# Row sums of attention: merging added pairs of probability tiles by accumulating DMAs

## The chip, the cores and the metric

The kernel runs on one core of a Trainium2 chip, as one program. The metric is the device time of one execution in microseconds (us); lower is better. The median of three runs of the kernel before is 3506.79 us (3504.61 to 3517.21).

## What is computed

A layer norm, then causal self-attention (16 heads of 32, 4 sequences of 2048 tokens, width 512) and a gated feed-forward part, both added to the input. All is float32. The part that matters here is the softmax of the attention:

```python
x = L0_attn_x                      # (4, 2048, 512)
xn = _layernorm(x, axis=-1)
# attention: H = 16 heads, HEAD_DIM = 32
scores = jnp.einsum('bhqd,bhkd->bhqk', q, k)
scores = jnp.where(causal, scores, -jnp.inf)
attn = jax.nn.softmax(scores / np.sqrt(HEAD_DIM), axis=-1)
ctx = jnp.einsum('bhqk,bhkd->bhqd', attn, v)
# ...
x = x + attention(xn) + ffn(xn)
```

The kernel doesn't divide the probabilities. It weighs the values with the raw exponentials, sums the exponentials of every query on the side, and multiplies the result by the reciprocal of the sum.

## The kernel before

Three stages run one after the other: `project_and_ffn`, `attention` and `project_out`. Only `attention` is touched.

Attention works on 16 groups: a group is one sequence and four heads. Its queries come in four blocks of 512, called units j = 0 to 3 here. Unit j meets 4(j+1) key tiles of 128 keys, so a group has 4 + 8 + 12 + 16 = 40 steps and the stage 640 steps. Step x handles one key tile kt of a unit for four heads:

- TensorE computes the transposed scores of the four heads (`scores`, line 887; on the last four tiles of a unit also the causal mask by a small matmul, line 893). Between them it computes chunks of plain scores for later units (`entry`, line 873), of which VectorE takes the maximum (`take`, lines 820 and 825); TensorE can be three chunks ahead of VectorE. The table `PLACES` spreads these chunks over the steps.
- ScalarE writes the exponentials into one of seven buffers `probs` of 128 x 2048 float32 (`exponentials`, line 770).
- TensorE weighs the values of step x-1 with the exponentials (`weigh`, into `o_ps`).
- GpSimd adds tiles together (`add_tile`, line 749), and TensorE sums the added tile over its keys with a matrix of ones (`total`, into `s_ps`). Both `weigh` and `total` record their matmuls at line 901, in `side_by_side`.

Which tiles are added is the table `SEG`. A unit's tiles go in pairs, and the last pair takes the last four tiles with it: unit 0 is one segment of four tiles; unit 1 is [0,1] and [2..7]; unit 2 is [0,1], [2,3], [4,5] and [6..11]; unit 3 is five pairs and [10..15]. That is 13 segments in a group. A segment is summed on its first buffer `SUM_AT` = 3 steps after its last tile: 13 sums in a group, each four matmuls that the profile shows as eight.

At the end of a unit ScalarE copies `o_ps` and `s_ps` out, VectorE takes reciprocals of the sum in four pieces (line 848, 5, 7, 8 and 9 steps after the unit's last step), GpSimd multiplies (line 760), and SyncE stores the block. SyncE's queue also loads keys and values for the group after the next while the last unit runs (line 664), and queries at the end of each unit (line 656).

The order on each engine is fixed by the loops over x. The buffer of each step (`BUF`) and who held it before (`HELD_BY`) come from a planner that takes the buffer whose planned release (`until`) is earliest; ScalarE waits for that holder's last reader.

Of the kernel before, what the change touches and what calls it, by code (L numbers as in the profile page):

```python
# [8 lines left out]
ALU = mybir.AluOpType  # L9
# [500 lines left out]
def attention(nc, q_hi, q_lo, k_hi, k_lo, v_all, ctx_t):  # L510
# [62 lines left out]
    def unit_ended(x):  # L573
        if not 0 <= x < NX_STEP:
            return None
        g, j, kt, n = step(x)
        return g * NB + j if kt == STEPS[j] - 1 else None
# [7 lines left out]
    SEG_OF = {x: s for s, seg in enumerate(SEG) for x in seg}  # L585
    ADD_OF = {}
    for x in range(NX_STEP):
        if x != SEG[SEG_OF[x]][0]:
            ADD_OF[x] = len(ADD_OF)
    SUM_AT = 3  # L590
    BUF, HELD_BY, until = [], [], [(0, None)] * NPR
    for x in range(NX_STEP):
        slot = min(range(NPR), key=lambda s: until[s][0])
        seg = SEG[SEG_OF[x]]
        BUF.append(slot)
        HELD_BY.append(until[slot][1])
        until[slot] = (seg[-1] + SUM_AT + 1 if x == seg[0] else x + 3, x)

    END = NX_STEP + NORM_AT + 2

    with ExitStack() as ctx:
# [3 lines left out]
        def sem(name):  # L605
            return ctx.enter_context(nc.semaphore(name))
# [34 lines left out]
        ex_done = sem("probs_done")  # L641
        pv_done = sem("pv_done")
        tile_added = sem("tile_added")
        sm_done = sem("sum_done")
        o_cp = sem("o_copied")
        s_cp = sem("s_copied")
# [3 lines left out]
        with nc.Block() as block:  # L650
# [67 lines left out]
            def _(pool):  # L718
# [20 lines left out]
                def add_tile(x):  # L739
# [6 lines left out]
                    else:  # L746
# [2 lines left out]
                    nc.gpsimd.tensor_tensor(acc[:, :, col:], acc[:, :, col:], tile[:, :, col:], ALU.add)\  # L749
                        .then_inc(tile_added, 1)  # L750

                for x in range(END):
                    if x in ADD_OF:
                        add_tile(x)
                    u = unit_ended(x - NORM_AT)
                    if u is not None:
                        pool.wait_ge(rc_done, (u + 1) * TT)
                        if u >= 2:
                            pool.wait_ge(o_st[u % 2], u // 2 * 16)
                        nc.gpsimd.tensor_tensor(o_n[u % 2][:], o_sb[u % 2][:], s_sb[u % 2][:], ALU.mult)\  # L760
                            .then_inc(on_done, 1)

            @block.scalar
            def _(act):
                def exponentials(x, heads):
                    g, j, kt, n = step(x)
                    col = max(kt - j * TT, 0) * P
                    for h in heads:
                        act.wait_ge(qk_done, x * HG + h + 1)
                        nc.scalar.activation(pr[BUF[x]][:, h, col:], sT[(x * HG + h) % NS][:, col:],  # L770
                                             ACT.Exp, scale=SCALE).then_inc(ex_done, 1)

                for x in range(NX_STEP + 4):
                    if x < NX_STEP:
                        before = HELD_BY[x]
                        if before in ADD_OF:

                            act.wait_ge(tile_added, ADD_OF[before] + 1)
                            act.wait_ge(pv_done, before + 1)
                        elif before is not None:  # L780

                            act.wait_ge(sm_done, SEG_OF[before] + 1)
                        exponentials(x, (0, 1))

                    u = unit_ended(x - 1)
                    if u is not None:
                        if u >= 2:
                            act.wait_ge(on_done, u - 1)
                        act.wait_ge(pv_done, x)
                        nc.scalar.activation(o_sb[u % 2][:], o_ps[:], ACT.Copy).then_inc(o_cp, 1)  # L790
                    if x < NX_STEP:
                        exponentials(x, (2, 3))
                    u = unit_ended(x - 3)
                    if u is not None:
                        act.wait_ge(sm_done, SEG_OF[x - 3] + 1)
                        nc.scalar.activation(s_sb[u % 2][:], s_ps[:], ACT.Copy).then_inc(s_cp, 1)  # L796

            @block.vector
# [52 lines left out]
            def _(pe):  # L851
# [62 lines left out]
                def total(s):  # L914
                    seg = SEG[s]
                    g, j, kt, n = step(seg[0])
                    if kt == 0 and s > 0:
                        pe.wait_ge(s_cp, g * NB + j)

                    pe.wait_ge(tile_added, ADD_OF[seg[-1]] + 1)  # L920
                    side_by_side(s_ps, seg[0], [ones[:]] * HG, kt == 0, unit_ended(seg[-1]) is not None)\
                        .then_inc(sm_done, 1)

# [3 lines left out]
                for x in range(NX_STEP + 4):  # L927
                    for h in range(HG):
                        if x < NX_STEP:
                            scores(x, h)  # L930
                            for e in PLACES[x * HG + h]:
                                entry(e)
                        if h == 1:
                            if 1 <= x < NX_STEP + 1:
                                weigh(x - 1)
                            s = SEG_OF.get(x - SUM_AT)
                            if s is not None and SEG[s][-1] == x - SUM_AT:
                                total(s)


# [177 lines left out]
```

## Time and profile before

| | us |
|---|---|
| median of 3 runs | 3506.79 |
| the profiled execution, its own time | 3502.68 |
| span of the profile | 3501.0 |
| one group of attention, once the stage runs evenly | 130.40 |
| its units 0, 1, 2, 3 | 12.90, 25.99, 37.96, 53.55 |

The profile gives for each engine how long it was busy, and for each group of instructions the mean duration and the idle time just before it with what ended it. Busy times of matmuls overlap each other, since they are pipelined; the step from one start to the next tells what a matmul costs in a full row of them. The first group of attention, the two other stages and the last group differ from the even ones; fourteen groups between them repeat within 0.3 us.

### The profile page before, as it was taken

The page shows a single profiled execution, that of the slowest core. Times are in us where ns is not written, and L with a number is a line of the kernel's source. Part 1 is how long each engine was busy: PE and PEld are TensorE (multiplying, and loading weights), DVE is VectorE, ACT ScalarE, POOL GpSimd, SP SyncE. Part 2 cuts the span into 40 slices and gives each one's busy share as a digit, 9 for nine tenths or more (in the row PEclk, how much of TensorE's full clock was granted, in tenths as well). Part 3 has the DMA queues.
Part 4 walks back from the last instruction along what each step waited for, and adds up shares of the span by engine and source line. Part 5 has one row for each costly group of instructions (what it writes and reads, how often), then busy time and mean ns, then how long its engine had stood idle before and what let it go on. Part 6 is the DMA issues. An engine that isn't in the chain of part 4 may idle for free. (4 is left out here: it accounts for less than half of the span.)

```text
span 3501.0 us, 51040 instructions
## 1 busy us (share of the span) xinstructions
PE 3396.4 (97%) x18640; PEld 2095.0 (60%) x18640; DVE 2300.8 (66%) x4925; ACT 1734.1 (50%) x3363; POOL 1951.9 (56%) x709
## 2 busy tenths in 40 slices
PE   7999999999999799999999999999999999999699
PEld 6887887887887344544554554554554554554287
DVE  6554555555455687787787787787787787786122
ACT  4333333333333156666666666666666666666421
POOL 1212121211122377787787777777787787787743
PEclk9999999999999699999999999999999999999899
DMA  5343234333423723313313313313313313300277
GB/s 159 109 136 94 85 118 130 91 90 117 128 88 94 145 54 73 80 43 73 82 40 73 82 40 73 82 40 73 83 40 73 83 40 73 82 19 10 81 264 253
DMA packets 219739, 314.50 MB, mean 90 GB/s; under 512 B 17632, under 2 KB 84192, under 8 KB 219488
## 3 DMA queue, kind: packets, MB, share of 16 engines
q1 hardware_dynamic: 211040, 294.46, 31.6%
q10 hardware_dynamic: 8448, 16.78, 1.3%
q8 instruction: 147, 2.41, 0.3%
q14 instruction: 104, 0.85, 0.1%
HBM read 176.43 MB, written 134.22 MB: 89 GB/s over the span
## 5 line engine op out<-in xcount | busy, mean ns | idle before, releaser
L749 POOL TENSOR_TENSOR probs<-probs 128x2048 f32<-128x2048 f32 (+3 forms) x432 | 1556.6, 3605 | 507.5 <-ACT probs L770 484.6
L770 ACT ACTIVATE probs<-scores_t 128x512 f32<-128x512 f32 (+3 forms) x2560 | 1229.3, 535 | 858.6 <-PE scores_t L887 449.2
L820 DVE TENSOR_REDUCE m_part<-scores 128x1 f32<-128x512 f32 x1536 | 953.5, 681 | 210.0 <-PE scores L873 206.0
L873 PE MATMUL scores<-k_stack,q_stack 96*128 96x512 f32 (+2 forms) x2560 | 1035.6, 409 | 34.8 <-DMA v_group<-v_all 18.6
L887 PE MATMUL scores_t<-q_stack,k_stack 97*128 97x512 f32 (+2 forms) x2560 | 1005.1, 398 | 10.8 <-ACT probs L770 6.0
L887 PEld LDWEIGHTS scores_t<-q_stack,k_stack 97*128 97x128 f32 x2560 | 484.8, 190 | 538.9 <-ACT probs L770 271.5
L825 DVE CUSTOM_DVE_ANT_0 junk<-scores,tri 128x128 f32<-128x128 f32 (+3 forms) x1024 | 466.1, 488 | 224.4 <-PE scores L873 208.5
L901 PE MATMUL o_ps<-probs,v_group 128*32 128x512 f32 (+3 forms) x5120 | 600.9, 541 | 0.4 <-ACT probs L770 0.4
L873 PEld LDWEIGHTS scores<-k_stack,q_stack 96*128 96x128 f32 x2560 | 502.0, 197 | 116.3 <-DVE m_part L820 42.4
L210 POOL TENSOR_TENSOR x_block<-x_block,bias 128x512 f32<-128x512 f32 x68 | 137.6, 2051 | 625.6 <-DVE xn L328 625.6
L464 PE MATMUL ring<-a_hi,w_hi 128*128 128x512 f32 x768 | 305.0, 397 | 7.1 <-DVE f_out L438 3.0
L464 PE MATMUL ring<-a_lo,w_hi 128*128 128x512 f32 x768 | 304.0, 396 | 0.0
L464 PE MATMUL ring<-a_hi,w_lo 128*128 128x512 f32 x768 | 303.9, 396 | 0.0
L848 DVE RECIPROCAL s_sb<-s_sb 128x128 f32<-128x128 f32 x256 | 238.2, 938 | 70.6 <-ACT s_sb L796 70.6
L264 ACT ACTIVATE st_hi<-ring 128x512 fp32r<-128x512 f32 x128 | 76.2, 599 | 347.2 <-PE ring L464 342.5
L221 POOL TENSOR_TENSOR f_out<-f_out,x_block 128x512 f32<-128x512 f32 x64 | 82.0, 1294 | 290.2 <-DVE f_out L438 289.9
L893 PE MATMUL scores_t<-tri_b,ident_b 128*128 128x128 bf16 x1024 | 237.6, 232 | 0.0
L901 PE MATMUL s_ps<-probs,ones 128*32 128x512 f32 x1664 | 217.5, 594 | 8.3 <-POOL probs L749 8.3
L464 PE MATMUL ring<-w_hi,b_hi 128*128 128x512 f32 x512 | 206.8, 404 | 2.1 <-DVE st_lo L355 2.1
L464 PE MATMUL ring<-w_hi,b_lo 128*128 128x512 f32 x512 | 202.4, 395 | 0.0
L464 PE MATMUL ring<-w_lo,b_hi 128*128 128x512 f32 x512 | 202.3, 395 | 0.0
L901 PEld LDWEIGHTS o_ps<-probs,v_group 128*32 128x32 f32 x5120 | 100.7, 108 | 164.4 <-issue 96.9
(86 smaller groups left out, 3290.4 us busy)
## 6 DMA issues: line engine op xcount, KB each, us to landing
q_stack<-q_hi SPq DMA_DIRECT2D x128, 256.0 KB, 4.5
k_stack<-k_hi SPq DMA_DIRECT2D x128, 256.0 KB, 6.2
x_block<-in_x SPq DMA_DIRECT2D x17, 1024.0 KB, 6.5
q_hi<-st_hi SPq DMA_DIRECT2D x64, 256.0 KB, 2.6
q_lo<-st_lo SPq DMA_DIRECT2D x64, 256.0 KB, 3.3
k_hi<-st_hi SPq DMA_DIRECT2D x64, 256.0 KB, 3.5
k_lo<-st_lo SPq DMA_DIRECT2D x64, 256.0 KB, 4.3
v_all<-v_st SPq DMA_DIRECT2D x64, 256.0 KB, 2.3
```

Of the source, the lines that this page charges most:

```text
L210: nc.gpsimd.tensor_tensor(buf[:, t, :], buf[:, t, :], bias[:], ALU.add).then_inc(res_done, 1)
L221: nc.gpsimd.tensor_tensor(f_out[c % 2][:], f_out[c % 2][:], xb[blk % 2][:, t, :], ALU.add).then_inc(part_done, 1)
L464: last = nc.tensor.matmul(out[:], lhs, rhs, start=(k == 0), stop=(k == len(pairs) - 1))
L749: nc.gpsimd.tensor_tensor(acc[:, :, col:], acc[:, :, col:], tile[:, :, col:], ALU.add)\
L770: nc.scalar.activation(pr[BUF[x]][:, h, col:], sT[(x * HG + h) % NS][:, col:], ACT.Exp, scale=SCALE).then_inc(ex_done, 1)
L820: nc.vector.tensor_reduce(dst, mx[s][:], AX_X, ALU.max).then_inc(mx_freed, 1)
L825: nc.vector.tensor_tensor_reduce(out=junk[s][:, 0:w], in0=mx[s][:, 0:w], in1=tri[:, BLK - w:BLK], scale=1.0, scalar=MASKED, op0=ALU.add, o ...
L848: nc.vector.reciprocal(sums, sums).then_inc(rc_done, 1)
L873: nc.tensor.matmul(dst[:, 0:w], qs[(g * NB + j) % NQ][0:QK_ROWS, h, r * P:(r + 1) * P], ks[g % 2][0:QK_ROWS, h, c * BLK:c * BLK + w], star ...
L887: last = nc.tensor.matmul(dst[:, col:], ks[g % 2][0:QK_ROWS + 1, h, kt * P:(kt + 1) * P], qs[(g * NB + j) % NQ][0:QK_ROWS + 1, h, col:], s ...
L893: last = nc.tensor.matmul(dst[:, d:d + P], ident_b[:], tri_b[:], start=False, stop=True, skip_group_check=True)
L901: done = nc.tensor.matmul(dst[h * HD:(h + 1) * HD, col:], lhs[h], pr[BUF[x]][:, h, col:], start=first, stop=last)
```

## The change

Pairs that are neither a unit's first nor part of its last segment are no longer summed by TensorE. There are two in unit 2 and four in unit 3, six in a group, 96 in all. When such a pair has been added, GpSimd issues a DMA that adds the pair's buffer (1 MiB) into the buffer of the unit's first pair (`merge`, with `accum_op=ALU.add`). The first pair is summed once, after the last merge. A group has seven sums in place of 13.

- The merge of a segment whose last tile is e stands in GpSimd's order two steps later, ahead of the addition of that step. It waits for the addition, and for the transfer before it (`merged`), since all go into the same buffer.
- The unit's first pair is summed at the last merged pair's e + 5: at the step kt = 10 of unit 2 and kt = 14 of unit 3 (before, at kt = 4). TensorE's `total` then also waits for `merged`.
- A merged pair's buffer is held to e + 5, the first pair's to its sum. ScalarE waits for `merged` where it writes over a merged pair. Counted from the planner's tables, a buffer is taken again at least 3 steps after its planned release before, and at least 1 step after.
- Sums are numbered in their new order (`SUM_NO`), for those who wait for them.

```diff
-    SUM_AT = 3
+    SUM_AT, MERGE_AT, MERGE_STEPS = 3, 2, 3
+    INTO, MERGE_OF, SUM_STEP = {}, {}, {}
+    for s, seg in enumerate(SEG):
+        g, j, kt, n = step(seg[0])
+        if kt == 0:
+            base = s
+        if kt > 0 and len(seg) == 2:
+            INTO[s], MERGE_OF[s] = base, len(MERGE_OF)
+            SUM_STEP[base] = seg[-1] + MERGE_AT + MERGE_STEPS
+        else:
+            SUM_STEP[s] = seg[-1] + SUM_AT
...
-        until[slot] = (seg[-1] + SUM_AT + 1 if x == seg[0] else x + 3, x)
+        if x != SEG[s][0]:
+            free = x + 3
+        elif s in INTO:
+            free = SEG[s][-1] + MERGE_AT + MERGE_STEPS
+        else:
+            free = SUM_STEP[s] + 1
+        until[slot] = (free, x)
...
+                def merge(s):
+                    pool.wait_ge(tile_added, ADD_OF[SEG[s][-1]] + 1)
+                    if MERGE_OF[s]:
+                        pool.wait_ge(merged, MERGE_OF[s] * 16)
+                    nc.gpsimd.dma_start(pr[BUF[SEG[INTO[s]][0]]][:].rearrange("p h q -> p (h q)"),
+                                        pr[BUF[SEG[s][0]]][:].rearrange("p h q -> p (h q)"),
+                                        accum_op=ALU.add).then_inc(merged, 16)
+
                 for x in range(END):
+                    s = SEG_OF.get(x - MERGE_AT)
+                    if s in INTO and SEG[s][-1] == x - MERGE_AT:
+                        merge(s)
                     if x in ADD_OF:
                         add_tile(x)
...
+                        elif before is not None and SEG_OF[before] in INTO:
+
+                            act.wait_ge(merged, (MERGE_OF[SEG_OF[before]] + 1) * 16)
+                            act.wait_ge(pv_done, before + 1)
...
                     pe.wait_ge(tile_added, ADD_OF[seg[-1]] + 1)
+                    if s in LAST_MERGE:
+                        pe.wait_ge(merged, (LAST_MERGE[s] + 1) * 16)
...
-                            s = SEG_OF.get(x - SUM_AT)
-                            if s is not None and SEG[s][-1] == x - SUM_AT:
+                            for s in SUMS_AT.get(x, []):
                                 total(s)
```

GpSimd's order from the end of unit 2 to the last segment of unit 3 of the first group, before; L749 are the additions, L760 the multiplication for a unit that ended ten steps earlier:

```order
L760 TENSOR_TENSOR o_norm<-o_sb,s_sb 128x512
L749 TENSOR_TENSOR probs<-probs 128x4x256
L749 TENSOR_TENSOR probs<-probs 128x4x128
L749 TENSOR_TENSOR probs<-probs 128x2048 x5
L760 TENSOR_TENSOR o_norm<-o_sb,s_sb 128x512
L749 TENSOR_TENSOR probs<-probs 128x2048 x2
```

The same place after; L779 are the merges, the additions are now L772 and the multiplication L794:

```order
L794 TENSOR_TENSOR o_norm<-o_sb,s_sb 128x512
L772 TENSOR_TENSOR probs<-probs 128x4x256
L772 TENSOR_TENSOR probs<-probs 128x4x128
L772 TENSOR_TENSOR probs<-probs 128x2048 x2
L779 DMA probs<-probs 128x2048
L772 TENSOR_TENSOR probs<-probs 128x2048
L779 DMA probs<-probs 128x2048
L772 TENSOR_TENSOR probs<-probs 128x2048
L779 DMA probs<-probs 128x2048
L772 TENSOR_TENSOR probs<-probs 128x2048
L794 TENSOR_TENSOR o_norm<-o_sb,s_sb 128x512
L779 DMA probs<-probs 128x2048
```

Each merge stands between the addition that completes its pair and the addition of the next tiles; all later additions are queued behind it.

TensorE in unit 3 of the first group, one full step and the sum that follows, before:

```order
L901 MATMUL o_ps<-probs,v_group 32x512 x4
L887 MATMUL scores_t<-q_stack,k_stack 128x512
L873 MATMUL scores<-k_stack,q_stack 128x512
L887 MATMUL scores_t<-q_stack,k_stack 128x512
L873 MATMUL scores<-k_stack,q_stack 128x512
L887 MATMUL scores_t<-q_stack,k_stack 128x512
L873 MATMUL scores<-k_stack,q_stack 128x512
L887 MATMUL scores_t<-q_stack,k_stack 128x512
L873 MATMUL scores<-k_stack,q_stack 128x512
L901 MATMUL o_ps<-probs,v_group 32x512 x4
L901 MATMUL s_ps<-probs,ones 32x512 x4
```

TensorE in the same unit after, around its step kt = 14, where the sum of the first pair now stands (lines moved: 925 and 931 are the scores and their mask, 911 the chunks, 939 `side_by_side`):

```order
L925 MATMUL scores_t<-q_stack,k_stack 128x256
L931 MATMUL scores_t<-tri_b,ident_b 128x128
L911 MATMUL scores<-k_stack,q_stack 128x384
L939 MATMUL o_ps<-probs,v_group 32x384 x4
L939 MATMUL s_ps<-probs,ones 32x512 x4
L925 MATMUL scores_t<-q_stack,k_stack 128x256
L931 MATMUL scores_t<-tri_b,ident_b 128x128
L911 MATMUL scores<-k_stack,q_stack 128x512
```

Between the unit's first steps and this place no `s_ps` row is left but the one of the unit before; the scores, chunks and weighings keep their order.

## Rows read from the trace of the kernel before

**Rows 1.** The page: busy time, share of span, instructions.
```profile
PE 3396.4 (97%) x18640; PEld 2095.0 (60%) x18640; DVE 2300.8 (66%) x4925; ACT 1734.1 (50%) x3363; POOL 1951.9 (56%) x709
L901 PE MATMUL s_ps<-probs,ones 128*32 128x512 f32 x1664 | 217.5, 594 | 8.3 <-POOL probs L749 8.3
```

**Rows 2.** TensorE's waits from 800 to 3240: us in total, times, longest.
```profile
PE scores L873 <- DMA v_group<-v_all: 18.6, 1, 18.6
PE scores L873 <- DVE m_part L820: 11.4, 36, 0.5
PE scores_t L887 <- ACT probs L770: 3.2, 16, 0.2
```

**Rows 3.** Windows, units 0 to 3 of one group: window, length, busy, clock, DMA share, GB/s.
```profile
1994.21:2007.11 12.90, 12.52 (x84) 6.51 (x83) 10.81 (x18) 7.77 (x19) 8.37 (x4) 1.00 0.54 116
2007.11:2033.10 25.99, 25.48 (x161) 12.88 (x161) 22.75 (x56) 15.54 (x35) 20.62 (x6) 1.00 0.14 39
2033.10:2071.06 37.96, 37.96 (x243) 19.53 (x242) 28.89 (x88) 23.99 (x50) 31.21 (x11) 1.00 0.10 26
2071.06:2124.61 53.55, 53.55 (x329) 26.65 (x328) 41.33 (x89) 33.01 (x68) 42.01 (x13) 1.00 0.41 94
sum 130.40, PE 129.51 PEld 65.57 DVE 103.78 ACT 80.30 POOL 102.21; mean PE 32.38 PEld 16.39 DVE 25.95 ACT 20.08 POOL 25.55
```

**Rows 4.** Timeline of TensorE, unit 3: start, duration, instruction; two steps.
```profile
2099.27 1.06 PE L901 MATMUL o_ps<-probs,v_group 128*32 128x512 f32 x8
2100.27 0.50 PE L887 MATMUL scores_t<-q_stack,k_stack 97*128 97x512 f32 x1
...
2102.35 1.06 PE L901 MATMUL o_ps<-probs,v_group 128*32 128x512 f32 x8
2103.24 1.04 PE L901 MATMUL s_ps<-probs,ones 128*32 128x512 f32 x8
2104.21 0.50 PE L887 MATMUL scores_t<-q_stack,k_stack 97*128 97x512 f32 x1
```

**Rows 5.** Timeline of VectorE, unit 3: maxima of four chunks, one reciprocal.
```profile
2086.80 2.48 DVE L820 TENSOR_REDUCE m_part<-scores 128x1 f32<-128x512 f32 x4 [0.16 <-PE scores L873]
2089.20 0.94 DVE L848 RECIPROCAL s_sb<-s_sb 128x128 f32<-128x128 f32 x1
```

**Rows 6.** Timeline of SyncE's queue in unit 3: loads of keys.
```profile
2082.24 0.30 SPq L664 DMA_DIRECT2D k_stack<-k_hi  x1
...
2107.82 0.34 SPq L679 DMA_DIRECT2D ctx_t<-o_norm  x1
2108.21 0.43 SPq L664 DMA_DIRECT2D k_stack<-k_hi  x1
```

**Rows 7.** Timeline of GpSimd, unit 3, its first four whole pairs.
```profile
2080.74 4.58 POOL L749 TENSOR_TENSOR probs<-probs 128x2048 f32<-128x2048 f32 x1 [2.16 <-ACT probs L770]
2087.72 4.58 POOL L749 TENSOR_TENSOR probs<-probs 128x2048 f32<-128x2048 f32 x1 [2.40 <-ACT probs L770]
2094.98 4.58 POOL L749 TENSOR_TENSOR probs<-probs 128x2048 f32<-128x2048 f32 x1 [2.68 <-ACT probs L770]
2101.97 4.59 POOL L749 TENSOR_TENSOR probs<-probs 128x2048 f32<-128x2048 f32 x1 [2.42 <-ACT probs L770]
```

**Rows 8.** Timeline of TensorE, unit 3, weighing of kt = 13 and what follows.
```profile
2115.98 0.85 PE L901 MATMUL o_ps<-probs,v_group 128*32 128x384 f32 x8
2116.76 0.39 PE L887 MATMUL scores_t<-q_stack,k_stack 97*128 97x256 f32 x1
```

**Rows 9.** Timeline of GpSimd, unit 2: addition of the pair [2,3].
```profile
2042.79 4.60 POOL L749 TENSOR_TENSOR probs<-probs 128x2048 f32<-128x2048 f32 x1 [1.17 <-ACT probs L770]
```

**Rows 10.** Timeline of TensorE, unit 2, weighing of kt = 9 and what follows.
```profile
2063.41 0.85 PE L901 MATMUL o_ps<-probs,v_group 128*32 128x384 f32 x8
2064.19 0.38 PE L887 MATMUL scores_t<-q_stack,k_stack 97*128 97x256 f32 x1
```

**Rows 11.** DMA issues of the whole kernel: count, KB each, median us to landing.
```profile
part<-f_out SPq DMA_DIRECT2D x64, 256.0 KB, 2.0
res<-part SPq DMA_DIRECT2D x16, 1024.0 KB, 6.1
wo_raw<-in_w SPq DMA_DIRECT2D x4, 256.0 KB, 3.7
k_stack<-k_hi SPq DMA_DIRECT2D x128, 256.0 KB, 6.2
```

**Rows 12.** DMA from 3305 to 3320: GB/s moved in 40 slices.
```profile
GB/s 148 0 0 0 0 0 22 169 257 344 333 366 279 175 218 279 257 224 268 240 191 339 371 355 311 355 388 399 388 404 399 421 410 399 415 399 393 377 393 366
```

**Rows 13.** Windows at the start of attention; the clock is third from the end.
```profile
1180.00:1190.00 10.00, 10.00 (x33) 5.67 (x32) 8.29 (x14) 3.37 (x6) 0.00 (x0) 0.50 0.00 0
1195.00:1200.00 5.00, 4.73 (x24) 2.34 (x24) 4.74 (x9) 1.37 (x4) 2.84 (x2) 1.00 0.11 25
```

More of the change, by code:

```diff
@@ L589, in attention @@
             ADD_OF[x] = len(ADD_OF)
-    SUM_AT = 3
+    SUM_AT, MERGE_AT, MERGE_STEPS = 3, 2, 3
[9 more added lines that the diff above has]
+            SUM_STEP[s] = seg[-1] + SUM_AT
+    SUM_NO = {s: n for n, s in enumerate(sorted(SUM_STEP, key=lambda s: (SUM_STEP[s], s)))}
+    SUMS_AT = {}
+    for s in SUM_NO:
+        SUMS_AT.setdefault(SUM_STEP[s], []).append(s)
+    LAST_MERGE = {base: MERGE_OF[s] for s, base in INTO.items()}
     BUF, HELD_BY, until = [], [], [(0, None)] * NPR
@@ L593, in attention @@
         slot = min(range(NPR), key=lambda s: until[s][0])
-        seg = SEG[SEG_OF[x]]
+        s = SEG_OF[x]
         BUF.append(slot)
         HELD_BY.append(until[slot][1])
-        until[slot] = (seg[-1] + SUM_AT + 1 if x == seg[0] else x + 3, x)
+        if x != SEG[s][0]:
[5 more added lines that the diff above has]
+        until[slot] = (free, x)
     END = NX_STEP + NORM_AT + 2
@@ L643, in attention @@
         tile_added = sem("tile_added")
+        merged = sem("pair_merged")
         sm_done = sem("sum_done")
@@ L779, in _ @@
                             act.wait_ge(pv_done, before + 1)
+                        elif before is not None and SEG_OF[before] in INTO:
+                            act.wait_ge(merged, (MERGE_OF[SEG_OF[before]] + 1) * 16)
+                            act.wait_ge(pv_done, before + 1)
                         elif before is not None:
-                            act.wait_ge(sm_done, SEG_OF[before] + 1)
+                            act.wait_ge(sm_done, SUM_NO[SEG_OF[before]] + 1)
                         exponentials(x, (0, 1))
@@ L794, in _ @@
                     if u is not None:
-                        act.wait_ge(sm_done, SEG_OF[x - 3] + 1)
+                        act.wait_ge(sm_done, SUM_NO[SEG_OF[x - 3]] + 1)
                         nc.scalar.activation(s_sb[u % 2][:], s_ps[:], ACT.Copy).then_inc(s_cp, 1)
```

## The prediction

> **What bounds the kernel now.** The page comes first: TensorE is busy for 97% of the span, every other engine for 66% or less [rows 1]. Busy matmuls overlap, so I read TensorE's waits next. Over 2440 us of mostly attention they come to some 40 us, and half of that is one load at the stage's start [rows 2]. Then the windows: an even group of attention takes 130.4 us, TensorE is busy for 129.5 of them, VectorE for 103.8 and GpSimd for 102.2 [rows 3]. So in attention whatever leaves TensorE shortens the time, until another engine or a transfer is late. GpSimd is the one to watch: in unit 3 it is busy for 42.0 of 53.55 us [rows 3].
>
> **What the removed sums are worth.** In unit 3 a step without a sum goes from 2099.27 to 2102.35, 3.08 us; the next, with one, from 2102.35 to the start of the next weighing at 2106.26, 3.91 us. Closer: 1.00 us from a weighing to the next scores without a sum, 1.86 us with one [rows 4]. A sum costs 0.86 us of TensorE's path. Six fewer in a group are 5.2 us, and 16 groups give 82.6 us. The count fits the page: 1664 records now are 13 sums x 16 groups x 8 records [rows 1], and 896 would be left.
>
> **What VectorE takes back.** A step with four full chunks costs VectorE 2.48 us, and 0.94 us more where a reciprocal falls, 3.42 us in all [rows 5], against 3.08 us of TensorE without a sum. The reciprocals stand at kt = 4, 6, 7 and 8. At kt = 4, 6 and 8 of units 2 and 3 a sum goes, so six steps of a group turn from 3.9 us, where VectorE fits, to 3.08 us, where it is 0.34 us short. That bounds this cost by 0 (TensorE three chunks ahead hides it) and 2.0 us in a group. I take 1.0, the middle, since the lead of three chunks is partly used up already by the waits in rows 2.
>
> **What the merges cost GpSimd.** Issuing a DMA from GpSimd's queue does not occur in this trace. The nearest rows are issues on SyncE's queue, 0.30 to 0.43 us each [rows 6]. From below I take 0, from above 3 us (two thirds of an addition; no row excludes it). In unit 3 two steps without sums last 6.16 us and hold one addition of 4.58 us [rows 4, 7], so 1.6 us are free for an issue. Up to there it costs nothing; I take about 1 us, hidden.
>
> **What the chain of transfers costs.** This is the term that decides. Every merge waits for the one before, and TensorE's sum of the first pair waits for the last. So the wait is a race between N transfers in a row and the steps from the first merge to the sum.
> - Unit 3, N = 4: the first merge can be issued when the second pair has been added, at 2080.74 + 4.58 = 2085.3 [rows 7]. The sum will stand behind the weighing of kt = 13, now at 2115.98 and followed by scores at 2116.76 [rows 8]. That is 31.5 us, of which four removed sums take 3.4. The window is 28.1 us, or 7.0 us for each transfer.
> - Unit 2, N = 2: from 2042.79 + 4.60 = 2047.4 [rows 9] to 2064.2 [rows 10], less two sums, is 15.1 us, or 7.5 us each.
> Call L the time from one merge's issue to its landing. Beyond 7.0 us TensorE waits 4L - 28.1 us in unit 3, and beyond 7.5 us also 2L - 15.1 us in unit 2. During such a wait nothing else fills TensorE: the next scores are queued behind the sum, then ScalarE and VectorE run dry. GpSimd meanwhile stands at the next merge with the additions of the next pair behind it.
>
> What is L? No row shows an accumulating transfer. 1 MiB from HBM lands 6.1 us after its issue; 256 KB land in 3.7 us from HBM and in 2.0 us where the source is SBUF [rows 11]. The first and second of these give 2.4 us for 768 KB, so 3.2 us for each further MiB. An accumulation reads 1 MiB of source and 1 MiB of destination and writes 1 MiB. Lowest bound: 3.9 us, the fixed part of the small store (2.0 us less 0.6 us for its bytes at 421 GB/s, the highest rate seen [rows 12]) and 2.5 us for 1 MiB at that rate, as if the second read were free. Highest: 12.2 us, two whole passes of 6.1. Between them: 6.1 + 3.2 = 9.3 us, one pass and the bytes of a second. I take 9.3, because the loads get in the way too: a MiB of keys starts at 2082.2, beside the first merge, and two more from 2108.2, beside the last, and under such load 256 KB take 6.2 us to land [rows 6, 11].
>
> With L = 9.3 TensorE waits 37.2 - 28.1 = 9.1 us in unit 3 and 18.6 - 15.1 = 3.5 us in unit 2.
>
> ScalarE's reuse of buffers comes later: the third merge would land at 2085.3 + 27.9 = 2113.2, and its buffer is taken for kt = 14, behind the step of the waiting sum. It adds nothing that the sum's wait does not already hold. SyncE's queue moves past no wait of its own.
>
> **The sum.** For a group: -5.2 (sums) + 1.0 (VectorE) + 9.1 + 3.5 (chain) = +8.4 us. Times 16, +134 us. The profiled execution took 3502.7 us, 4 us under the median, so the forecast is **3637 us**, 3.8% slower.
>
> **Rivals.**
> - **The transfers keep up** (L up to 7.0 us): -5.2 + 1.0 = -4.2 us a group, -67 us, **3436 us**; with VectorE's cost at zero 3420. For it: the last part of the kernel moves up to 421 GB/s [rows 12], at which two MiB read take 5.0 us, and with the 1.4 us fixed part of an SBUF store that is 6.4. Against it: the loads at the first and last merge of unit 3 [rows 6] use up the 0.6 us left. Chance 0.30.
> The Trainium skill, "DMA: Bandwidth & Descriptors", section "Anatomy of one DMA", puts a GpSimd DMA at 2.0 us plus its bytes at 436 GB/s, and "Collectives: The Full Stack", section "The bandwidth ceiling: the fold count and why AG ≠ RS ≠ AR", says that a reduce costs two source reads and not the arithmetic. An estimate from the two is 2.0 + 2 x 2.4 = 6.8 us, just inside the window, and the time of this rival; no run here shows it yet.
> - **The gain is eaten up** (L of about 7.5 to 8 us, or 2.5 us to issue): with L = 7.7, 2.7 + 0.3 - 4.2 = -1.2 us a group, **3484 us**; with L = 8.0, 3.9 + 0.9 - 4.2 = +0.6 us, 3512 us. If the issue takes 2.5 us, GpSimd is 0.9 us late at each of six merges, which is as much as a sum, and nothing is gained even with fast transfers. Within 0.5% (3489 to 3524) I give 0.12.
> - **The DMA's adding is slow** (L of 12.2 us and more): 20.7 + 9.3 - 4.2 = 25.8 us a group, +413 us, **3915 us**. TensorE would then stand 20 us in each unit 3, and its clock could fall: after the 18.6 us wait at the stage's start it ran at 0.50, 1.2 GHz, and was back at 1.00 by 1195 [rows 2, 13]. Chance of 12.2 or more 0.15; between 8.2 and 12.2, the forecast's own case, 0.43.
> - **The change does less than it says**: the order of instructions shows the six sums gone from each group and six DMAs on GpSimd, so this is worth nothing.
>
> **How the numbers follow.** The forecast's case and the slow one are one mechanism with two sizes of L: slower by over 0.5% has 0.43 + 0.15 = 0.58, faster 0.30, within 0.5% 0.12. Half a per cent, 17 us, is about what a measurement of this kernel can tell from no change. The likeliest case's own range, L from 8.2 to 12.2, is 3531 to 3915. Because the faster case holds 0.30, the range goes down to 3420, and up to 3930: it leaves out the tail beyond L = 12.3 only.
>
> **What would show it.** After the change, the group of `total` in unit 2 and unit 3 has waits on a DMA `probs<-probs`: about 9 and 3.5 us long, once each in a group, some 200 us in total. The DMA issues of `probs<-probs` land 9 us after issue, 96 of them. `s_ps` has 896 records. A group lasts 139 us in place of 130.4, units 0 and 1 unchanged, unit 3 at 53.55 - 3.4 + 9.1 = 59 us. If GpSimd's additions show idle time that ends with `probs<-probs` of a DMA but TensorE shows none, the transfers kept up. If TensorE's waits at `s_ps` end with a GpSimd addition, the issue is what costs. The forecast is wrong if an accumulation runs at the rate of a copy, since all of the loss hangs on 2 us of L in 9.

## The result, and the profile after

The changed kernel takes 3724.65 us (median of 4 runs, 3714.2 to 3750.75) against 3507.92 us for the kernel before on the same chip: 217 us slower, a ratio of 1.062 with a 95% interval of 1.0565 to 1.0674. The forecast was 3637 us, 3.8% slower, with a range of 3420 to 3930. The execution whose profile is read below took 3733.09 us.

The page of the changed kernel, the lines that answer to [rows 1] and [rows 11]. TensorE's share has fallen from 97 to 93%, though it has 96 sums less; its granted clock, the row of tenths, no longer stays at 9 through the stage.

```profile
PE 3462.5 (93%) x17872; PEld 2125.2 (57%) x17872; DVE 2304.3 (62%) x4925; ACT 1739.4 (47%) x3363; POOL 2033.1 (54%) x805
PEclk9999999999997989989889889888899998898799
L939 PE MATMUL s_ps<-probs,ones 128*32 128x512 f32 x896 | 136.1, 682 | 165.0 <-DMA probs<-probs 160.0
probs<-probs POOLq DMA_DIRECT2D x96, 1024.0 KB, 7.3
```

The sums are 896 records, as counted. What ends TensorE's idle time ahead of them is the DMA `probs<-probs`, which lands 7.3 us after its issue in the median, counted over all 96.

TensorE's waits from 1100 to 3500 in the changed kernel (us in total, times, longest), the view of [rows 2]:

```profile
PE s_ps L939 <- DMA probs<-probs: 154.6, 31, 12.4
PE scores L911 <- DMA v_group<-v_all: 18.2, 1, 18.2
PE scores L911 <- DVE m_part L858: 11.2, 35, 0.5
```

The timeline of GpSimd in unit 3 of one group of the changed kernel, the view of [rows 7]: start, duration, instruction, idle time before it and what ended it.

```profile
2183.57 4.59 POOL L772 TENSOR_TENSOR probs<-probs 128x2048 f32<-128x2048 f32 x1 [1.30 <-ACT probs L804]
2188.45 0.87 POOL L779 DMA_DIRECT2D probs<-probs  x1 [0.30 <-POOL probs L772]
2189.72 4.58 POOL L772 TENSOR_TENSOR probs<-probs 128x2048 f32<-128x2048 f32 x1 [0.40 <-ACT probs L804]
2197.80 0.88 POOL L779 DMA_DIRECT2D probs<-probs  x1 [3.50 <-PE o_ps L939]
2198.41 4.89 POOL L772 TENSOR_TENSOR probs<-probs 128x2048 f32<-128x2048 f32 x1
2205.33 0.88 POOL L779 DMA_DIRECT2D probs<-probs  x1 [2.03 <-DMA probs<-probs]
...
2212.84 0.88 POOL L779 DMA_DIRECT2D probs<-probs  x1 [0.79 <-PE o_ps L939]
```

The four merges are issued 9.35, 7.53 and 7.51 us apart: each leaves when the one before has landed, with GpSimd standing idle ahead of it. Two of these waits are put down to `o_ps`, which had long been done; the instruction waits for the addition and the last merge, and only the merge was late. The two merges in the middle landed after 7.0 us, and the next was issued half a microsecond later; the first, beside 1 MiB of loads, landed after 8.8 us, and the last, beside 2 MiB of them, after 10.9 us.

TensorE at the same place, four rows of its timeline:

```profile
2214.72 0.85 PE L939 MATMUL o_ps<-probs,v_group 128*32 128x384 f32 x8
2223.85 1.94 PE L939 MATMUL s_ps<-probs,ones 128*32 128x512 f32 x8 [8.28 <-DMA probs<-probs]
2226.19 0.78 PE L911 MATMUL scores<-k_stack,q_stack 96*128 96x512 f32 x1
...
2242.45 0.48 PE L911 MATMUL scores<-k_stack,q_stack 96*128 96x512 f32 x1
```

The sum waits 8.3 us. Then it takes 1.94 us where a sum took 1.04 [rows 4], and a chunk of scores 0.78 us until shortly before 2242. The windows there (columns as in [rows 3]; the clock is third from the end) say why:

```profile
2215.00:2224.00 9.00, 0.72 (x12) 0.18 (x8) 0.61 (x4) 0.00 (x0) 8.71 (x3) 0.64 1.03 235
2224.00:2240.00 16.00, 16.00 (x64) 7.72 (x64) 7.89 (x17) 5.84 (x13) 6.14 (x3) 0.50 0.63 137
2245.00:2255.00 10.00, 9.62 (x65) 5.18 (x58) 8.35 (x14) 5.79 (x14) 5.36 (x3) 1.00 0.18 44
```

During the wait the clock falls to 0.50, 1.2 GHz, and it stays there for 16 us of full work after it. Before the change this stretch ran at 1.00. From the weighing of kt = 13 to that of kt = 1 of the next group took 11.8 us before (2115.98 to 2127.82) and takes 29.1 us now (2214.72 to 2243.82). The 17.3 us more are the moved sum, 0.9, the wait, 8.3, and what is left over, about 8, which I put down to the low clock: half of the 16 us at half the clock.

Windows of the whole unit 2 and unit 3 with the group's end, the changed kernel; they answer to the last two units of [rows 3]:

```profile
2135.86:2173.57 37.71, 36.60 (x227) 18.95 (x227) 28.75 (x88) 23.95 (x50) 32.04 (x12) 1.00 0.37 82
2173.57:2239.85 66.28, 57.82 (x297) 28.60 (x296) 42.21 (x90) 33.57 (x68) 47.52 (x18) 0.83 0.68 152
```

A group now takes 136.6 to 154.1 us (the second to the fifteenth, called the fourteen even groups below; from the starts of the weighings), 144 in the middle, against 130.4. Units differ from group to group: unit 3 takes 60.6 to 69.1 us, unit 2 mostly 37 to 39 but 40 in one group and 45 in two, unit 0 12.9 to 17.3. Of the three shortest groups (136.6 to 139.6 us), two are ones in which the low clock lasted only 3.7 to 3.8 us beyond a wait of 8.4 and 9.1 us; in the third the wait was 3.7 us. In the others 17.5 to 25.5 us of low clock followed the wait of unit 3, except once, after the longest wait of all, 12.4 us, where it was 3.8. So the length of the wait alone does not set the price.

### The profile page after: what moved, and what is told of

It is laid out like the page before. It is cut to its first block and busy times, and to the rows that moved or that the text cites. A ratio compares the mean times of both kernels' runs of the same rounds, so it can differ in the third digit from the quotient of the medians.

```text
span 3731.3 us, 49695 instructions
## 1 busy us (share of the span) xinstructions
PE 3462.5 (93%) x17872; PEld 2125.2 (57%) x17872; DVE 2304.3 (62%) x4925; ACT 1739.4 (47%) x3363; POOL 2033.1 (54%) x805
## 3 DMA queue, kind: packets, MB, share of 16 engines
q1 hardware_dynamic: 211040, 294.46, 29.6%
## 5 line engine op out<-in xcount | busy, mean ns | idle before, releaser
L772 POOL TENSOR_TENSOR probs<-probs 128x2048 f32<-128x2048 f32 (+3 forms) x432 | 1572.0, 3640 | 495.0 <-ACT probs L804 475.8
L911 PE MATMUL scores<-k_stack,q_stack 96*128 96x512 f32 (+2 forms) x2560 | 1094.9, 432 | 34.9 <-DMA v_group<-v_all 18.2
L925 PE MATMUL scores_t<-q_stack,k_stack 97*128 97x512 f32 (+2 forms) x2560 | 1045.9, 414 | 14.6 <-ACT probs L804 8.4
L925 PEld LDWEIGHTS scores_t<-q_stack,k_stack 97*128 97x128 f32 x2560 | 513.3, 201 | 586.9 <-ACT probs L804 346.7
L939 PE MATMUL o_ps<-probs,v_group 128*32 128x512 f32 (+3 forms) x5120 | 626.3, 563 | 0.4 <-ACT probs L804 0.4
L911 PEld LDWEIGHTS scores<-k_stack,q_stack 96*128 96x128 f32 x2560 | 531.9, 208 | 125.4 <-DVE m_part L858 54.2
L939 PE MATMUL s_ps<-probs,ones 128*32 128x512 f32 x896 | 136.1, 682 | 165.0 <-DMA probs<-probs 160.0
L931 PE MATMUL scores_t<-tri_b,ident_b 128*128 128x128 bf16 x1024 | 256.9, 251 | 0.0
L931 PEld LDWEIGHTS scores_t<-tri_b,ident_b 128*128 128x128 bf16 x1024 | 109.6, 107 | 168.9 <-issue 130.1
```

The source lines that it names most:

```text
L911: nc.tensor.matmul(dst[:, 0:w], qs[(g * NB + j) % NQ][0:QK_ROWS, h, r * P:(r + 1) * P], ks[g % 2][0:QK_ROWS, h, c * BLK:c * BLK + w], star ...
L925: last = nc.tensor.matmul(dst[:, col:], ks[g % 2][0:QK_ROWS + 1, h, kt * P:(kt + 1) * P], qs[(g * NB + j) % NQ][0:QK_ROWS + 1, h, col:], s ...
L931: last = nc.tensor.matmul(dst[:, d:d + P], ident_b[:], tri_b[:], start=False, stop=True, skip_group_check=True)
L939: done = nc.tensor.matmul(dst[h * HD:(h + 1) * HD, col:], lhs[h], pr[BUF[x]][:, h, col:], start=first, stop=last)
```

## The experiments

Twelve kernels ran. The theory at the start (A): TensorE waits because transfers in a row outlast the steps given to them, and half of the loss is the clock that falls in the wait. Rivals: GpSimd is held up by issuing and by standing before merges (B), and the loads beside the merges are what makes them long.

**Filling the wait (e1_fill).**

```diff
+                    if s in LAST_MERGE and j == 3:
+                        for _ in range(FILL):      # FILL = 9
+                            for h in range(HG):
+                                nc.tensor.matmul(s_ps[h * HD:(h + 1) * HD, :], ones[:], tri[:], start=True, stop=True)
                     if s in LAST_MERGE:
                         pe.wait_ge(merged, (LAST_MERGE[s] + 1) * 16)
```

> The changed kernel, with TensorE kept busy while it would wait: nine rounds of four matmuls of a constant tile (9 x 0.86 = 7.7 us) stand ahead of the wait for the last merge in unit 3; their output is overwritten. Theory A (the wait of 8.3 us itself is half of the loss, and the fall of TensorE's clock behind it the other half): the clock stays at 1.00 in unit 3, the wait shrinks to under 1 us, and a group falls from 143.7 to about 135.5 us, so 3724 - 16 x 8.2 = about 3595 us. Rival B (the clock is only a symptom and the loss sits in the waits and in late additions of GpSimd): the time stays at 3724, within 15 us.

Measured: 3655.78 us (3647.9 to 3664.09), 69 us below the changed kernel. That is half of what A expected, but far outside B. Its waits at `s_ps` are left with 43.0 us in 28 places, up to 5.5 us long. In ten of the fourteen even groups unit 3 took 58 to 60 us; in four it still took 66 to 71 us, and those four are the ones in which the clock fell. Two neighbouring groups show this most plainly. In one TensorE waited 1.77 us at the sum and kept its clock, in the next it waited 1.67 us and the clock fell to 0.50 for 17 us. Their units 3 (columns as in [rows 3]):

```profile
2691.96:2752.02 60.06, 58.20 (x369) 27.77 (x368) 40.87 (x89) 33.14 (x68) 47.65 (x18) 1.00 0.70 153
2828.01:2893.93 65.92, 64.16 (x369) 30.60 (x368) 42.20 (x90) 33.70 (x68) 47.64 (x18) 0.90 0.70 153
```

With the same count of matmuls and almost the same wait, the low clock costs 5.9 us here, and another 1.7 us in the unit 0 that follows (14.59 us for 12.91). Filling unit 3 for 7.7 us did not cover every wait, and unit 2 was not filled at all. So I made the test sharper at the end (e9_fill_all).

**A quarter of the bytes (e2_quarter).** Only the first head's 512 columns of each merge are moved.

```diff
-                    nc.gpsimd.dma_start(pr[BUF[SEG[INTO[s]][0]]][:].rearrange("p h q -> p (h q)"),
-                                        pr[BUF[SEG[s][0]]][:].rearrange("p h q -> p (h q)"),
+                    nc.gpsimd.dma_start(pr[BUF[SEG[INTO[s]][0]]][:, 0, :],
+                                        pr[BUF[SEG[s][0]]][:, 0, :],
```

> The changed kernel, but each merge moves one head's 256 KB in place of 1 MiB, so the merged pairs are left out of three of four heads' sums. All issues, waits and the order stay. Theory A (the time from issue to landing, four in a row, is what makes TensorE late): landings of some 3 us, no wait at the sum, clock 1.00, and only the gain of 4.75 us a group is left: about 3507 - 76 = 3431 us. Rival B (GpSimd is held up by issuing and by the order, whatever the size): over 3507 us still. Rival C (issue costs GpSimd some 0.9 us, and a second wait, at GpSimd's additions, takes the place of the first): between 3450 and 3507.

Measured: 3441.75 us, ratio 0.9814 (0.9791 to 0.9836). Same 96 issues, same waits in the code, same order: the whole loss goes, and the gain of the removed sums shows. It is 11 us above A's figure, since only the fourteen even groups gain 4.8 us each, and the rest of the program nothing. Rival B as I had put it, issuing and order whatever the size, falls.

**Copying in place of adding (e3_copy).** `accum_op=ALU.add` is left out of the transfer, so the merged pairs are missing from the sums.

> The changed kernel, but the 96 transfers of 1 MiB copy in place of adding, so the addition of merged pairs is left out. Theory A1 (the second read of an accumulation is what makes it long): a copy lands about 2.5 to 3 us earlier, at 4.5 to 5 us in the median, the chain of four fits its 27 us, and the time is about 3431 us. Rival A2 (the path from GpSimd's queue has a long fixed part, and reading twice costs little): landing stays at 6.5 us or more, and the time at over 3600.

Measured: 3440.99 us, ratio 0.9812 (0.9787 to 0.9836), a landing of 4.7 us. From the DMA issues of the two kernels, the quarter first:

```profile
probs<-probs POOLq DMA_DIRECT2D x96, 256.0 KB, 3.4
```

```profile
probs<-probs POOLq DMA_DIRECT2D x96, 1024.0 KB, 4.7
```

With the same megabyte, adding costs 2.6 us more than copying (7.3 against 4.7), which is 1 MiB at 403 GB/s, close to the 421 GB/s of [rows 12]. So the addition's price is what a second read would cost, as theory A1 had it; these two runs cannot tell a second read from arithmetic that takes as long. An even group of this kernel lasts 125.6 us: the removed sums are worth 4.8 us a group net of all else, and the whole program is 65 us faster. The Trainium skill says the same of the two reads ("Collectives: The Full Stack", section "The bandwidth ceiling: the fold count and why AG ≠ RS ≠ AR": a reduce is slow because it needs two source reads, not because of the add), and this pair of runs agrees with it in size.

**The first pair's sum later in unit 3 (e4_sum_late3).**

```diff
-            base = s
+            base, base_x = s, seg[0]
...
-            SUM_STEP[base] = seg[-1] + MERGE_AT + MERGE_STEPS
+            SUM_STEP[base] = (base_x + STEPS[j] - 1 + SUM_AT if j == 3 else seg[-1] + MERGE_AT + MERGE_STEPS)
```

> The whole computation; in unit 3 the sum of the first pair stands four steps later, beside the unit's last sum, in place of at kt = 14. Nothing else changes. Theory A (a race between four transfers in a row, 35.4 us, and a window of 27 us): the window grows by four steps, some 12 us, to 39 us, the wait in unit 3 and the low clock behind it are gone; unit 2 keeps its wait of 1 to 3 us. A group of 127 to 129 us, 3455 to 3485 us in all, faster than before the change. Rival B (GpSimd is late, since it stands in front of each merge): its late additions now stop ScalarE at the buffers and TensorE at the last sum, and the time stays above 3600.

Measured: 3581.36 us, ratio 1.0206 (1.0185 to 1.0227). Both expectations missed: 143 us better than the changed kernel, but still slower than before. The wait at the sum went, and another took its place. ScalarE's timeline in this kernel, at the first step of a group:

```profile
2167.20 0.61 ACT L804 ACTIVATE probs<-scores_t 128x128 f32<-128x128 f32 x3 [1.91 <-POOL probs L772]
...
2172.35 1.09 ACT L804 ACTIVATE probs<-scores_t 128x512 f32<-128x512 f32 x2 [4.05 <-DMA probs<-probs]
```

The buffer that step 0 of the next group writes is that of the fourth merged pair, whose transfer has not landed; a little earlier the last segment's additions are late as well. With seven buffers, giving TensorE more time ran into the buffers, and the clock still fell: TensorE worked for 141 us at 0.50 in the even groups.

**The loads away from unit 3 (e5_loads_late).** The loads of keys and values for the group after the next come 12 steps later.

```diff
-                    if 3 <= x < NX_STEP + 3:
-                        g, j, kt, n = step(x - 3)
+                    if 3 <= x - LATER < NX_STEP + 3:
+                        g, j, kt, n = step(x - LATER - 3)
...
-                            sp.wait_ge(pv_done, x - 2)
+                            sp.wait_ge(pv_done, x - 2 if x <= NX_STEP else NX_STEP)
```

> The changed kernel, with the four loads of keys and values of a group issued 12 steps later, after unit 3 and its merges. Theory A (the loads lengthen the first and the last merge of unit 3, to 9.3 and 10.7 us against 7.5 us of the two between): all four land after 7.5 us, the chain shrinks from 35 to 30 us, the wait from 8.3 to about 3 us, and the clock falls rarely. A group of 129 to 131 us, 3495 to 3530 us in all. Rival D (an accumulation beside loads is no slower; the first and last are long for another reason): 3724, within 20 us.

Measured: 3711.74 us (3692.6 to 3715.78), hardly better. The first two merges of unit 3 are now 7.5 to 7.9 us apart (in one group 9.1), where they were mostly 9.4 to 10.2, so the loads did make the first one long. The chain and the wait came out as A had them: in an even group the four merges have landed 29.6 to 31.5 us after the first issue, and TensorE's wait in unit 3 is 2.6 to 4.5 us. In unit 2 the wait grew, to 1.0 to 3.8 us: the two merges there are now mostly 8.1 to 10.9 us apart, where they were 7.5 to 8.9. The fourth load (at 2117.6 to 2119.1 us in one group) sits just before the first merge of unit 2 (2123.2), whose chain had no room.

What A had wrong is "the clock falls rarely". All of TensorE's waits for merges together shrank from 160.0 to 92.9 us:

```profile
PE s_ps L940 <- DMA probs<-probs: 92.9, 32, 5.7
```

But the clock fell behind the shorter waits too, in unit 2 as in unit 3: in the fourteen even groups TensorE worked for 374 us at 0.50, where in the changed kernel it was 269 us. Unit 3 took about 61 us in place of 66, and unit 2 took 45 to 47 us in eight groups and not in two. What the shorter waits gave, the clock took back.

**Fewer merges (e6_three, e7_four_late, e8_three_late).** With three merges in unit 3, the pair [8,9] is summed by TensorE at kt = 12, and the first pair at kt = 14; in unit 2 the first pair is summed at kt = 11.

```diff
-        if kt > 0 and len(seg) == 2:
+        if len(seg) == 2 and 0 < kt <= (0, 0, 4, 6)[j]:
             INTO[s], MERGE_OF[s] = base, len(MERGE_OF)
-            SUM_STEP[base] = seg[-1] + MERGE_AT + MERGE_STEPS
+            SUM_STEP[base] = seg[-1] + (0, 0, 6, 7)[j]
```

The start flag and the wait for the bank's copy move to whichever sum of a unit now comes first. In the version with four merges in unit 3 the two tuples end in 8 and 6. "Late" has the loads 12 steps later too.

> The whole computation, loads where they were. In unit 3 only three pairs are merged; the pair [8,9] is summed by TensorE again, and the sum of the first pair stays at kt = 14. In unit 2 that sum stands one step later, at kt = 11. Theory A: three transfers in a row take 9.3 + 7.5 + 7.5 = 24.3 us against a window of 27, two take 15.3 against 17, so no wait at a sum and a clock of 1.00. A group of 125.6 + 0.9 = 126.5 us, 3450 to 3470 us in all. Rival B (GpSimd's lateness is what costs): its additions are still 3 to 4 us behind at each merge, and the time stays above 3507.

> The whole computation, with all six merges, the loads 12 steps later, and the sum of the first pair one step later in units 2 and 3 (kt = 11 and 15). Theory A: four transfers take 30 us against a window of 27 + 3, two take 15.3 against 17; waits of under 1 us, no fall of the clock. 3441 to 3465 us. If the loads don't matter (rival D), the wait of unit 3 is still 5 us and the time above 3550.

> Five merges in a group as in the kernel with three merges in unit 3, and the loads 12 steps later. Theory A: with no wait left, moving the loads changes nothing: the same time as that kernel within 10 us, 3450 to 3470 us. If the loads slow GpSimd's or ScalarE's own work, it is faster by more.

| | merges in units 2 / 3 | loads | median us | ratio, 95% interval |
|---|---|---|---|---|
| e6_three | 2 / 3 | in unit 3 | 3511.49 | 1.0010 (0.9995 to 1.0026) |
| e7_four_late | 2 / 4 | later | 3516.38 | 1.0024 (1.0008 to 1.0040) |
| e8_three_late | 2 / 3 | later | 3491.76 | 0.9956 (0.9941 to 0.9972) |

All three run 208 to 233 us below the changed kernel, but none came to the 3441 to 3470 that A expected. No chain was late at its sum any more in e6_three, yet TensorE still waited. From its timeline, and from its list of waits:

```profile
2118.30 1.07 PE L942 MATMUL s_ps<-probs,ones 128*32 128x512 f32 x8 [1.61 <-POOL probs L775]
```

```profile
PE s_ps L942 <- POOL probs L775: 45.5, 31, 4.9
POOL probs L782 <- DMA probs<-probs: 77.9, 34, 4.0
POOL probs L782 <- PE o_ps L942: 50.0, 14, 3.9
```

The sum of [8,9] waits for GpSimd's addition, which is late because GpSimd stood before the merges ahead of it, 128 us in all. Unit 3 took 56 to 62 us in five groups, against 52 to 54 in the others; in these five the clock fell. So a part of rival B holds: issuing is cheap, but a wait in GpSimd's in-order queue for a transfer delays every addition behind it. Call this A'. Moving the loads helped e6_three by 20 us, so it was worth something once the chain of unit 2 had a step to spare.

**One merge in unit 2 (e10_three_one, e11_three_one_late, e12_four_one_late).** The first tuple of the diff above is (0, 0, 2, 6), and (0, 0, 2, 8) in the last kernel. The first pair of unit 2 is then summed at kt = 9.

> The whole computation, loads where they were; four merges in a group: three in unit 3, and only [2,3] in unit 2, so a chain of one there; [4,5] of unit 2 and [8,9] of unit 3 are summed by TensorE. Theory A': what is left of the loss in the kernel with three and two merges is GpSimd standing before a merge until the transfer ahead of it has landed, which makes its additions late; with one transfer in unit 2 that is gone there, and costs one sum (0.86 us). In unit 3 GpSimd still stands twice, and 1.6 us are lost at the sum of [8,9]. A group of 128 to 128.8 us; 3480 to 3500 us, 0.2 to 0.8% faster than before the change. Theory A (only chains of transfers that outlast their window count): 3441 + 2 x 0.86 x 16 = 3469 us.

> The same four merges, and the loads of keys and values 12 steps later. Theory A': the first merge of unit 3 lands in 7.5 us and not 9.3, so GpSimd stands 1.8 us less: 3465 to 3485 us, 10 to 20 us below the same kernel with the loads in place, and below the kernel with five merges and late loads (3492). Theory A: 3469 us, the same as with the loads in place.

> Four merges in unit 3, one in unit 2, loads 12 steps later, the sum of the first pair at kt = 15 of unit 3. One sum fewer than with three merges in unit 3 is worth 0.86 us a group, 14 us. A chain of four takes 30 us against a window of 30, and GpSimd stands three times. Theory A': the third standing makes the last segment's additions late and the gain is given back: 3490 to 3515 us, slower than with three merges in unit 3. Theory A: 3455 us, the fastest of all.

| | merges in units 2 / 3 | loads | median us | ratio, 95% interval |
|---|---|---|---|---|
| e10_three_one | 1 / 3 | in unit 3 | 3510.13 | 1.0007 (0.9994 to 1.0020) |
| e11_three_one_late | 1 / 3 | later | 3465.33 | 0.9872 (0.9855 to 0.9890) |
| e12_four_one_late | 1 / 4 | later | 3484.94 | 0.9936 (0.9919 to 0.9953) |

e11_three_one_late is the fastest whole kernel: 1.3% faster than before the change, 7% faster than the change. It lies at the lower edge of what A' had (3465 to 3485), and 4 us under A's 3469, so this run alone does not tell the two apart. The other two do, by their order: one transfer more in the chain of unit 3 makes e12_four_one_late 20 us slower although it removes a sum, as A' had it and A had not, though it came out 5 us below the 3490 of A'. e10_three_one missed both expectations by 10 us and more. It has 17 waits at `s_ps`, 39.7 us:

```profile
PE s_ps L942 <- POOL probs L775: 39.7, 17, 6.1
```

Fifteen of them are at the sum of [8,9] (33 us, up to 4.7), the other two in the last group. Unit 3 lasts 52.7 to 53.2 us in eight of the fourteen even groups and 55 to 61 in five; these five are those in which the clock fell behind such a wait of 1.7 to 3.5 us. In the even groups e10_three_one is 40.8 us longer than e11_three_one_late: 22.8 us more of waits at `s_ps` (25.7 against 2.9), and 35.6 us worked at 0.50 against none, half of which is 17.8. Together that is 40.6. A' had priced the waits at 1.6 us a group and left the clock out. In e11 unit 3 is 51.2 us in nine of fourteen groups, and an undisturbed group lasts 127.3 us, 3.1 less than before, for four sums.

**Filling every wait (e9_fill_all).** As e1_fill, but 13 rounds in unit 3 and 3 in unit 2.

> The changed kernel with so many matmuls of a constant tile ahead of the sum of the first pair that TensorE hardly waits: 13 rounds in unit 3 (11.2 us) and 3 in unit 2 (2.6 us); their output is overwritten. That is 13.8 us of extra TensorE work in a group. Theory A (the fall of the clock after a wait costs as much as the wait): no wait of over 1 us, clock 1.00, every group 125.6 + 13.8 = 139.4 us, so 3441 + 221 = about 3660 us, 60 us faster than the changed kernel though it does more. Rival B (the clock costs nothing of its own): the filling is longer than the waits it takes the place of, so the time is 3725 us or more.

Measured: 3649.77 us, ratio 1.0397 (1.0377 to 1.0417), 75 us faster than the changed kernel. The same window of the changed kernel and of this one:

```profile
1740.00:1880.00 140.00, 128.19 (x724) 64.55 (x722) 97.51 (x237) 74.91 (x158) 101.06 (x36) 0.89 0.45 101
```

```profile
1740.00:1880.00 140.00, 139.02 (x897) 68.72 (x896) 104.00 (x250) 80.97 (x171) 107.49 (x37) 1.00 0.49 106
```

The clock is 1.00, and the groups from the third on last 139.3 to 139.6 us, against the 139.4 worked out beforehand. TensorE does 13.8 us of useless work in every group and the program is 75 us faster. The transfers are no faster in this kernel: the median landing is 7.4 us, and GpSimd stands 145 us before its merges, as in the changed kernel (146). What changed is that TensorE does not stand still, and so keeps its clock. Rival B of this test falls.

## Why the prediction was right, and where it was short

- **The sign, and the mechanism.** The forecast's own case was that four transfers in a row outlast the steps from the first merge to the sum. That is what ran: issued at 2188.45, the last landed at the latest by 2223.85, 35.4 us or 8.8 each, where I had taken 37.2. The window from the first issue to the end of the weighing, 27.1 us, had been put at 28.1. The wait came out at 8.3 us for 9.1. In unit 2 of this group the chain took 15.2 us against a window of 14.1, and the wait was 1.1 us where I had 3.5. All waits at `s_ps` for the DMA together are 160.0 us, for 12.6 x 16 = 202 forecast.
- **L = 9.3 us** was a middle between bounds, and too high for a transfer by itself: without loads beside it a merge lands in 7.0 to 7.5 us, and the next is issued 0.5 us later. It was near the mean of unit 3's chain only since loads lengthen the first and the last one there, which I had named as a reason. The estimate of 6.8 us from two pages of the Trainium skill, which stood beside the rival, is nearer to the undisturbed transfer, and it leaves out the loads.
- **The sums.** 0.86 us each and six in a group, 896 records: right. **VectorE** was to take back 1.0 us a group; what is taken back, by VectorE or by something else, is 0.4 (5.2 less the 4.8 of e3_copy). **The issue** occupies GpSimd for 0.88 us on record, and the next addition can start 0.61 us after it; I had 1 us, hidden. e2_quarter shows that it is hidden.
- **The step that failed** is "The sum". It has terms for sums, VectorE and the chain, and none for TensorE's clock. I had the row for it, 0.50 after the long wait at the stage's start, and used it only in the rival with a wait of 20 us. The clock was at 0.50 behind the wait of 8.3 us shown above. Its price is read from the fourteen even groups as a whole, before, changed, copying and with every wait filled (columns as in [rows 3]):

```profile
1342.16:3168.54 1826.38, 1813.96 (x11370) 918.03 (x11369) 1453.27 (x3472) 1123.16 (x2353) 1430.72 (x435) 1.00 0.27 63
1356.95:3387.62 2030.67, 1873.38 (x10698) 944.16 (x10697) 1455.94 (x3472) 1127.41 (x2353) 1501.82 (x518) 0.91 0.45 100
1341.28:3101.25 1759.97, 1745.69 (x10698) 895.68 (x10697) 1444.61 (x3472) 1123.13 (x2353) 1477.75 (x519) 1.00 0.43 116
1351.92:3303.95 1952.03, 1938.17 (x12489) 954.19 (x12488) 1444.64 (x3472) 1123.07 (x2353) 1504.31 (x518) 1.00 0.48 104
```

The changed kernel is 204 us longer there than the one before: 143 us of waits at `s_ps`, less 66 for the sums (by the copying kernel), and 127 for the rest. Two things say that this rest is the clock. In these groups TensorE worked for 269 us at 0.50; half of that, 135 us, is what the low clock costs if work at half the clock takes twice as long, which is an estimate. And with the clock kept at 1.00 by the filling there is no rest: 1760 + 14 x 13.8 = 1953 us, against 1952 measured.

- **"A group lasts 139 us, units 0 and 1 unchanged, unit 3 at 59 us"**: the group is 144, unit 3 mostly 66, and unit 0 up to 4.4 us longer, since the low clock reaches into it. Unit 1 is unchanged.
- **"ScalarE's reuse of buffers comes later"** holds for this kernel, and e4_sum_late3 shows how close it was.
- **The rivals.** "The transfers keep up" was priced at 3436 us; the two runs in which they do keep up took 3441 and 3442. The condition was what didn't hold: 7.0 us for each of four. With the loads in the way the first and the last took longer, and with them out of the way, in e5_loads_late, the merges were still 7.5 us apart and a wait of 2.6 to 4.5 us stayed.
- **The size.** For an even group +8.4 us were forecast and +14.6 measured: waits 10.2 for 12.6, the sums and what is taken back -4.7 for -4.2, and the clock 9.1 for nothing. In all, +134 forecast and +217 measured. That the time lies inside the range is luck in part: the upper end was there for slower transfers, and the clock used it.

Three things stay open. I did not try loads placed where no chain of either unit runs together with the change's own two sum steps, nor merges into two separate buffers, which would need no wait of one for another. And that e10_three_one waits for the additions so much more often than e11 is put down to the first merge, which takes 9 to 10 us beside the loads, from the comparison of the two runs alone. Why the clock falls behind one wait of 1.7 us and not behind the next, no run here shows.

## What to carry to other kernels

When work leaves the bounding engine for a chain of transfers, count the chain, N times the time from issue to landing under the loads that run there, against the steps up to the one who waits, and keep the wait for a transfer out of any in-order queue that others need. A wait on TensorE costs more than its length when the clock falls in it: look at the granted clock behind each wait, and price that stretch too. The best version here was not one of those with the most sums removed (six, +6.2% and, with later loads and sums, +0.2%) but the one whose chains had room (four, -1.3%). Shortening the waits without ending them gained 13 us in e5_loads_late, as the clock fell behind the short ones too.

## What the runs showed of the hardware

- An accumulating DMA of 1 MiB from SBUF to SBUF, issued by GpSimd, lands in 7.0 to 7.4 us in the median, a copy of the same size in 4.7 us, an accumulation of 256 KB in 3.4 us. In unit 3 of the changed kernel the first accumulation, beside 1 MiB of loads of keys and values, mostly landed after 8.8 to 9.7 us, and the last, beside 2 MiB of them, mostly after 10.2 to 11.4 us, where the two between landed after 7.0 us at best; the loads' own `v_group` landed in 9.9 us for 7.7 before.
- Of accumulations that wait for each other, the next was issued 0.5 us after the landing of the one before (6.98 us to landing, 7.51 us to the next issue).
- Issuing it takes 0.88 us on GpSimd's record; an addition that follows at once takes 4.88 us for 4.58.
- TensorE's clock fell to 0.50 in a wait of 8.3 us and, in two other groups, in waits of 2.1 and 2.2 us in unit 2 (the sum behind each took 1.94 and 1.93 us). Behind the 8.3 us wait it was at 0.50 for 16 us of full work; behind waits of 8.4, 9.1 and 12.4 us in other groups for less than 4 us. In e1_fill it fell behind a wait of 1.67 us and stayed at 1.00 behind one of 1.77 us. "TensorE: Matmul & The Clock Gate", section "Part 1: The HAM clock gate (the "warmup" mystery)" of the Trainium skill calls the low state the default one, which activity releases; the rows agree with that in kind.
- Matmuls whose result is thrown away, put in place of the wait, kept the clock at 1.00 and made the program 75 us faster.
